# Routing a group one iteration earlier in a fused convolution, attention and expert kernel

## What was changed

The group's fc1 and fc2 move from the section with the scores to the section with the keys of the same iteration. Router, picks and places move from the next iteration to the section with the scores of this one, so the row scatters of a group follow there. With that the iterations with tiles become five (a group of stage d exists only in the first of them, which routes two groups). The first four do 9, 10, 10 and 10 tiles; the fifth does two, then the rest. In a burst POOL issues results one tile later, and row scatters are listed ahead of them. VectorE's side work in the bursts is placed after single products instead of after whole tiles. The rounds of the schedule stay (9, 8, 8, 8, 8, 8 and 22 tiles). The core of the diff (orders of ScalarE, waits on banks and the first iteration's own order cut):

```diff
+BURST_TILES = [(4, 5), (5, 5), (5, 5), (5, 5), (2, 8)]
...
             def burst(i, part, between):          # POOL
                 first, end = BURSTS[i, part]
                 for t in range(first, end):
-                    if t > first:
-                        scatter_results(t - 1)
+                    if t > first + 1:
+                        scatter_results(t - 2)
                     between(t - first)
+                scatter_results(end - 2)
                 scatter_results(end - 1)
...
                 burst(i, 0, in_first)
-                run(d, row_destinations)
-                run(d, scatter, 0, 8 if i < NG + 2 else 16)
+                if i == MIX:
+                    run(d, row_destinations)
+                    run(d, scatter, 0, 8)
+                else:
+                    run(c, row_destinations)
+                    run(c, scatter, 0, 6 if i < NG + 1 else 16)
                 burst(i, 1, in_second)
...
-                    run(d, turn_wtok)             # TensorE, ahead of the first burst
+                    run(c, turn_n2)
                     turn_results(BURSTS[i - 1, 1][1] - 1)
                     run(b, turn_n1, 0)
-                run(b, turn_n1, 1)
-                run(d, router)
-                run(b, rotate)
-                run(a, pair_means)
-                run(b, queries, 0)
-                run(c, turn_n2)
-                run(b, queries, 1)
-                run(a, pair_variances)
-                run(b, bucket_sums)
-                run(b, turn_pooled)
-                run(b, keys)
-                run(b, values)
-                turn_rows(BURSTS[i, 0][0])
+                    run(b, turn_n1, 1)
+                    run(c, fc1, 0)
+                    run(b, rotate)
+                    run(a, pair_means)
+                    run(b, queries, 0)
+                    run(c, fc1, 1)
+                    run(b, queries, 1)
+                    run(a, pair_variances)
+                    run(b, bucket_sums)
+                    run(c, fc2, 0)
+                    run(b, turn_pooled)
+                    run(c, fc2, 1)
+                    run(b, keys)
+                    turn_rows(BURSTS[i, 0][0])
+                    run(b, values)
                 burst(i, 0)
                 run(b, scores, 0)
                 turn_results(BURSTS[i, 0][1] - 1)
+                run(d, places)
+                run(c, turn_wtok)
                 run(b, scores, 1)
+                run(c, router)
+                run(b, scores, 2)
                 run(a, convolution, 0)
-                run(b, scores, 2)
+                run(b, scores, 3)
                 run(a, convolution, 1)
-                run(b, scores, 3)
-                run(d, places)
                 run(b, turn_prob, 0)
                 run(b, turn_prob, 1)
-                run(c, fc1, 0)
                 run(b, attend, 0)
                 run(b, attend, 1)
                 run(b, turn_prob, 2)
                 run(b, turn_prob, 3)
-                run(c, fc1, 1)
+                run(c, places)
                 run(b, attend, 2)
                 run(b, attend, 3)
                 turn_rows(BURSTS[i, 1][0])
-                run(c, fc2)
                 burst(i, 1)
...
                 run(b, centre_scores, 0)          # VectorE, between the bursts
+                run(c, centre_logits)
                 run(b, centre_scores, 1)
                 run(b, centre_scores, 2)
+                run(c, first_pick)
                 run(b, centre_scores, 3)
-                run(d, row_places)
-                if i == NG + 2:
-                    run(d, schedule)
+                run(c, second_pick)
+                run(b, attended, 0)
                 run(a, centre1)
-                run(b, attended, 0)
+                run(c, row_places)
+                if i == NG + 1:
+                    run(c, schedule)
                 run(b, attended, 1)
-                run(c, centre3)
                 burst(i, 1, in_second)
...
-    for i in range(MIX, NG + 3):
+    for i in range(MIX, NG + 2):
         groups = stages(i)
         groups.pop("e", None)
+        if i > MIX:
+            groups.pop("d", None)
         iteration(i, **groups)
```

More of the change, by code:

```diff
@@ L566, in iteration @@
                 run(d, scatter, 0, 5)
-                if last:
-                    run(d, scatter, 5, 11)
-                else:
+                if not last:
                     run(c, rstd3)
                 run(a, token_sum)
-                run(a, unit_sum)
+                if not last:
+                    run(a, unit_sum)
             def mixed_iteration(i, a=None, b=None, c=None, d=None):
@@ L576, in mixed_iteration @@
                     run(c, residual)
+                    scatter(MIX - 4, 5, 3)
                     run(d, rstd3)
+                    scatter(MIX - 4, 8, 2)
                     run(c, rstd2)
-                run(a, group_rstd)
+                    run(a, group_rstd)
+                    scatter(MIX - 4, 10, 6)
+                    run(b, unit_sum)
+                else:
+                    run(a, group_rstd)
+                    if i == MIX + 1:
+                        scatter(MIX - 2, 8, 8)
                 def in_first(k):
-                    pass
+                    if k == 0:
+                        run(c, rstd3)
                 def in_second(k):
@@ L586, in in_second @@
                         run(a, token_rstd)
-                        run(c, rstd3)
                     if k == 1:
                         run(b, rstd2)
-                    if i < NG + 2:
-                        run(d, scatter, 8 + 2 * k, 2 if k < 4 else 0)
-                    if k == 3:
                         run(b, residual)
+                    if i == MIX:
+                        if k < 2:
+                            run(d, scatter, 8 + 4 * k, 4)
+                        if k == 2:
+                            run(c, row_destinations)
+                        if k == 2 or k == 3:
+                            run(c, scatter, 4 * k - 8, 4)
+                    elif i < NG + 1 and k < 4:
+                        run(c, scatter, 6 + 3 * k if k < 2 else 8 + 2 * k, 3 if k < 2 else 2)
+                    if k == 2:
                         run(a, token_sum)
@@ L744, in fc1 @@
                 if a == 0:
-                    wait(pe, pos_read, c)
+                    wait(pe, pos_read, c - 1 if c + 2 == MIX else c)
+                    if c + 2 > MIX:
+                        pe.wait_ge(ysum_ready, 2 * BURSTS[c + 1, 1][1])
                 for par in range(2):
@@ L751, in fc1, with fc2 @@
                         .then_inc(fc1_ready, 1)
-            def fc2(c):
+            def fc2(c, h):
                 pe.wait_ge(hid_ready, 4 * c + 4)
-                for q in range(NJ // 2):
+                for q in range(2 * h, 2 * h + 2):
                     for par in range(2):
@@ L762, in fc2 @@
                                       start=a == 0, stop=a == 1)
-                last.then_inc(y_ready, 1)
+                if h == 1:
+                    last.then_inc(y_ready, 1)
             def turn_wtok(d):
@@ L783, in places @@
                 pe.wait_ge(passed_ready, d + 1)
+                wait(pe, pos_read, d)
                 if d + 3 >= MIX:
-                    pe.wait_ge(ysum_ready, 2 * BURSTS[d + 3, 0][1])
+                    pe.wait_ge(ysum_ready, 2 * BURSTS[max(d + 2, MIX), 0][1])
                 bank = bk7
@@ L812, in banks_free @@
                     pe.wait_ge(kblk_ready, min(i, NG))
-                    pe.wait_ge(n2t_ready, min(i - 1, NG))
-                    pe.wait_ge(lsub_ready, i - 2)
+                    pe.wait_ge(hid_ready, 4 * (i - 1))
+                if q == 2 and part == 1:
+                    pe.wait_ge(lsub_ready, i - 1)
                 if q == 0 and part == 1:
@@ L825, in y_banks_free @@
                     pe.wait_ge(gvar_ready, 2 * min(i + 1, NG))
-                    pe.wait_ge(t2_ready, i - 2)
-                    pe.wait_ge(pos_read, i - 3)
+                    pe.wait_ge(t2_ready, i - 1)
                 else:
                     pe.wait_ge(tok_ready, min(i + 1, NG))
-                    pe.wait_ge(t2_ready, min(i - 1, NG))
-                    pe.wait_ge(pos_read, i - 2)
+                    pe.wait_ge(pos_read, i - 1)
             def up(t, q):
@@ L919, in mixed_iteration @@
                     run(c, attend, 3)
+                    run(b, turn_n1, 1)
+                    run(a, pair_means)
+                    run(b, rotate)
+                    run(b, queries, 0)
                     run(d, turn_wtok)
+                    run(b, queries, 1)
+                    run(a, pair_variances)
+                    run(d, router)
+                    run(b, bucket_sums)
[5 more added lines that the diff above has]
+                    run(c, fc1, 1)
+                    run(c, fc2, 0)
+                    run(c, fc2, 1)
+                    turn_rows(BURSTS[i, 0][0])
                 else:
-                    run(d, turn_wtok)
+                    run(c, turn_n2)
```

(153 more changed lines are left out.)

## The computation

```python
x = x + conv(gn(x))                          # depthwise 3x3, weights and pads as given
t = to_tokens(x)                             # 32 x 256 tokens x 64
y = ln(t)                                    # then attention:
y = y + softmax(q @ k.T * scale) @ v         # 32 pooled keys a head (4 hashes x 8 buckets)
y = y + gelu(ln(y) @ fc1 + b1) @ fc2 + b2
t = t + y
f = ln(t)
probs = softmax(f @ router.T)                # 8 experts
p, idx = top_k(probs, 2); p = p / sum(p)
t = t + sum_k p_k * (silu(f @ w1[e_k].T) * (f @ w3[e_k].T)) @ w2[e_k].T
```

## Where the time went without the edit

| | before |
|---|---|
| time, median of 3 (lowest to highest) | 840.74 us (839.35 to 843.68) |
| profiled execution: its time, its span | 841.85 us, 840.0 us |
| busy: PE, DVE, ACT, POOL | 77%, 56%, 44%, 44% |
| chain that ended last: PE, DVE, issue, POOL, DMA | 49%, 14%, 13%, 12%, 5% |
| mean granted TensorE clock, share of full speed | 0.865 |

### Profiler output for the unedited kernel

The page is one execution under the profiler, slowest core; times in us unless marked ns, Lnnn a source line. Parts: engine busy times, 40 slices in busy tenths (PEclk is TensorE's granted clock), DMA queues, the critical chain, the costliest instruction groups (busy, mean ns, idle before and its releaser), DMA issues.

```text
span 840.0 us, 14175 instructions
## 1 busy us (share of the span) xinstructions
PE 650.4 (77%) x4582; PEld 485.5 (58%) x4582; DVE 472.5 (56%) x1206; ACT 371.7 (44%) x715; POOL 368.6 (44%) x378
## 2 busy tenths in 40 slices
PE   2587989780889868987899778947893886999960
PEld 2465868560668646775577556735572554777740
DVE  2355678681275855676576645644371753566545
ACT  1144546450365536544655454524442442554530
POOL 2213144767025581557255625371545372443450
PEclk9676969595599998999799978987796997999995
DMA  2000000113132223401430144014413474555418
GB/s 82 0 14 13 1 14 13 33 64 97 47 102 89 73 79 99 126 27 54 149 122 25 58 151 123 23 58 145 136 51 95 128 194 132 151 171 165 151 40 300
DMA packets 46618, 75.51 MB, mean 90 GB/s; under 512 B 7488, under 2 KB 30048, under 8 KB 46544
## 3 DMA queue, kind: packets, MB, share of 16 engines
q1 hardware_dynamic: 35600, 57.67, 22.9%
q0 software_dynamic: 8640, 12.74, 4.6%
q10 hardware_dynamic: 2304, 4.20, 1.3%
HBM read 58.56 MB, written 16.47 MB: 89 GB/s over the span
## 4 chain that ended last, share of the span: by engine, by line
PE 49%; DVE 14%; issue 13%; POOL 12%; DMA 5%; ACT 4%; SPq 2%; POOLq 0%; ACTq 0%; DVEq 0%
PE bk L845 18%; PE bk L858 8%; POOL expert_rows L536 5%; PE bk L727 3%; PE bk L760 3%; DVE units L1476 2%; POOL expert_results L544 2%; PE bk L701 2%; PE bk L636 2%; PE bk L801 2%; PE bk L750 2%; PE bk L865 2%; DMA srow<-expert_results 2%; POOL rr L491 1%; DMA xin<-expert_rows 1%
## 5 line engine op out<-in xcount | busy, mean ns | idle before, releaser
L544 POOL DMA_INDIRECT expert_results<-yout,xin x142 | 142.1, 1001 | 230.4 <-DVE yout L1487 199.9
L845 PE MATMUL bk<-xs,wbuf 64*128 64x256 f32 x1704 | 216.0, 402 | 17.7 <-ACT xs L1070 9.8
L1476 DVE TENSOR_TENSOR units<-bk,silu 128x512 f32<-128x512 f32 x213 | 142.7, 688 | 128.7 <-ACT silu L1081 126.1
L845 PEld LDWEIGHTS bk<-xs,wbuf 64*128 64x128 f32 x1704 | 170.3, 197 | 59.0 <-issue 25.4
L1081 ACT ACTIVATE silu<-bk 128x512 f32<-128x512 f32 x213 | 126.0, 597 | 106.3 <-PE bk L845 106.2
L536 POOL DMA_INDIRECT expert_rows<-srow,pos x128 | 127.4, 995 | 58.1 <-issue 36.4
L858 PE MATMUL bk<-units,wbuf 128*64 128x256 f32 x852 | 108.9, 391 | 3.6 <-DVE yout L1487 3.6
L858 PEld LDWEIGHTS bk<-units,wbuf 128*64 128x64 f32 x852 | 55.3, 137 | 37.1 <-issue 12.3
L1075 ACT ACTIVATE ysb<-bk 128x256 f32<-128x256 f32 x71 | 27.3, 384 | 94.2 <-PE bk L858 94.2
L801 PE MATMUL bk<-const,xin 128*128 128x128 f32 x142 | 32.6, 314 | 46.4 <-DMA xin<-expert_rows 42.7
L491 POOL TENSOR_TENSOR rr<-vare,c_mhalf 128x16 f32<-128x16 f32 x8 | 24.6, 3075 | 82.8 <-DVE vare L1269 82.8
(11 more groups left out here) (192 smaller groups left out, 984.7 us busy)
## 6 DMA issues: line engine op xcount, KB each, us to landing
wbuf<-in_weights SPq DMA_DIRECT2D x71, 576.0 KB, 3.9
xin<-expert_rows SPq DMA_DIRECT2D x71, 130.0 KB, 3.3
expert_results<-yout,xin POOLq DMA_INDIRECT x142, 3.1
xg<-in_x SPq DMA_DIRECT2D x8, 256.0 KB, 2.8
expert_rows<-srow,pos POOLq DMA_INDIRECT x128, 2.4
srow<-expert_results SPq DMA_DIRECT2D x8, 256.0 KB, 5.3
srow<-expert_results ACTq DMA_DIRECT2D x8, 256.0 KB, 6.2
out<-hid ACTq DMA_DIRECT2D x8, 256.0 KB, 5.5
```

What stands on the lines that cost most here:

```text
L544: g.indirect_dma_start(results[:, :], bass.IndirectOffsetOnAxis(ap=xin[:, t % X_SLOTS, h, ROW - 1:ROW].bitcast(U32), axis=0), yout[:, t % ...
L845: last = mm(bank[:, ch * MT:(ch + 1) * MT], wbuf[part, t % W_SLOTS, at:at + P], xs[part, t % 2, :], start=True, stop=True)
L1476: tt(units[:, t % 2, q, :], h3_ps[q], silu[:, q, :], ALU.mult).then_inc(unit_ready, 1)
```

## Expected

TensorE was taken to set the time, through its own work and waits for rows. Removing 34, 13.90 and some 6 us and adding about 5 and 2 us gave about -47 us: 794 us, range 781 to 813.

## Timing with the edit

The edit saved 5.7% of the run time.

| | before | after |
|---|---|---|
| time, median (lowest to highest) | 840.05 us (838.23 to 843.68), 4 runs | 792.33 us (788.39 to 796.03), 4 runs |
| span of the profiled execution | 840.0 us | 787.8 us |
| mean granted TensorE clock | 0.865 | 0.897 |

The changed kernel takes 0.9426 of the time of before (95% interval 0.9363 to 0.9489), 48 us less by the medians.

The account below looks back on a forecast made before the run.

Parts of the forecast that it names:

- the sixth iteration's 34 us outside its tiles: Sixth iteration: eight tiles (38 us) in 72.7 us leave about 34 us of no tile work, counted as removed.
- the wait of 13.90 us in the fifth: Fifth iteration: TensorE's 13.90 us wait for the first tile's rows, counted as removed because tiles run further behind the scatters.
- Some 6 us of smaller row waits and slow first tiles elsewhere: Outside the fifth iteration's wait and the sixth iteration: smaller row waits and slow first tiles, some 6 us, counted as removed.
- the 2 us added for router and picks: Last iteration: router and picks between the bursts, about 10 us with no tile, partly covered by the old wait; 2 counted.
- 10 us without a tile in the last iteration: Last iteration: router and both picks between the bursts with nothing beside them, about 10 us with no tile.
- before the last round eight tiles instead of six follow the places, which hides nearly all of the 10.78 us: Before the last round: eight tiles after the places add 9.5 us of cover, hiding nearly all of the 10.78 us wait.
- in the first iteration fc1, gelu and fc2 stand ahead of the tiles, about 5 us: First iteration: fc1, gelu and fc2 ahead of the tiles, estimated to add about 5 us.
- The strongest way to the other side: VectorE stalls attention by 12 us or more each iteration, POOL delays buffer-freeing result scatters: about 850 us; slower given 0.05.

## Looking back

### Why the prediction was right in its size, and where two steps missed

The main cause of the measured 48 us is that TensorE no longer waits at the start of an iteration for rows that had only just been scattered. Before, it waited 42.7 us for rows in five places, 31.9 us of it at the start of four iterations and 10.8 us at the last round; after, only the one at the last round is left, 8.2 us. With the old six iterations and the old places of fc and router, and only seven tiles an iteration instead of eight or nine, so that tiles run further behind the scatters, the kernel took 802.58 us, 40 us less than before. The other way it is shown for one place: when the first row load of iterations two to five of the changed kernel was made to wait for the newest group's rows as well, a row wait of 22.4 us came back in the second iteration and the kernel took 809.74 us. In the later iterations nothing came back, so there the earlier scatters alone would do.

The prediction called two things removed: the sixth iteration's 34 us outside its tiles, and the wait of 13.90 us in the fifth. Both went. Before, these two iterations had 39 and 34 us of other time; the one iteration that stands for them now has 82.9 us with ten tiles, so 35 us. But most of that is the row waits, not the iteration: with six iterations kept and tiles further behind, the two had 25 and 18 us. Against these 43 us, taking the iteration away is worth about 9 us; that it is the missing iteration itself was argued from the windows, not tried alone.

"Some 6 us of smaller row waits and slow first tiles elsewhere" was too small. The three iterations in the middle (second to fourth) lost 15 us outside their tiles. In the third iteration of the kernel after, the section with the keys takes 15.4 us from its first turn to the first tile, with fc1 and fc2 in it, where before it took 17.8 us without them, 2.0 us of it a row wait. The section with the scores takes 16.9 us instead of 20.7 us, with router and places in fc's stead. The granted clock of that iteration is 1.00 instead of 0.94. How much belongs to each of these was not taken apart.

That the total came so close is in part luck, since the terms missed in opposite ways. For the last two iterations the prediction counted 46 us (34 and 13.90 us, less the 2 us added for router and picks); by the windows it was 38 us, short by about the 8.21 us of row wait that stayed. The middle gave 15 us where 6 us were counted, and the first iteration cost 0.6 us where 5 us were counted.

The prediction's 10 us without a tile in the last iteration, for router and picks between the bursts, was right: from the turn of the tokens at 591.54 us to the next tile at 601.75 us it is 10.2 us. The timeline of VectorE in the kernel after shows the chain, a step every 0.25 us:

```profile
597.28 0.22 DVE L1452 TENSOR_REDUCE pk<-prest 128x8 f32<-128x64 f32 x1
597.53 0.22 DVE L1453 TENSOR_TENSOR peq<-prest,pk 128x64 f32<-128x64 f32 x1
597.79 0.22 DVE L1454 TENSOR_TENSOR peq<-peq,const 128x64 f32<-128x64 f32 x1
```

The first step that failed: "before the last round eight tiles instead of six follow the places, which hides nearly all of the 10.78 us". The wait only fell to 8.21 us. It was read as a wait for the last row scatters, but it ends a chain on SyncE: a weight slot comes free, then nine pad stores are issued in 9.7 us, then the rows are loaded. That chain starts when the tile four before is done, so more tiles ahead of it hide nothing. In the old pipeline with tiles further behind the scatters twelve tiles followed the places, and the wait was still 9.2 us; in the kernel before the nine stores stood there too and took 10.56 us. With the nine stores spread over the three tiles before, the kernel took 781.64 us, some 10 us less than the changed kernel. The page "DMA: Bandwidth & Descriptors" of the Trainium skill (section Anatomy of one DMA — SWDGE (gpsimd) path) says that a wait on a semaphore is done by the issuing sequencer before dispatch, not by the DMA engines. The trace agrees: while SyncE went through the stores and waited for them to land, the row load behind them stood 12.8 us, though its rows were there.

The second: "in the first iteration fc1, gelu and fc2 stand ahead of the tiles, about 5 us". The first tile begins at 221.3 us, 6 us sooner than before (227.3 us), with all of that ahead of it. The order of the last ramp iteration had held up a sum and two reciprocal square roots on POOL behind eleven row scatters, and the statistics on VectorE came late; the change moves both. Moving the scatters alone gave 839.99 us, the same time as before; that the two together bring the 6 us was not tried. The first iteration then took 78.8 us instead of 72.1 us, with waits of 4.45 us in its scores and 3.11 us in a tile for VectorE, which now routes two groups there. So start and length nearly cancel, 0.6 us in all, and the cost lies in another place than was said.

The strongest way to the other side, VectorE holding up the attention section by 12 us in every iteration, did not come: TensorE's largest wait there was 4.45 us, in the first iteration. Nor did POOL hold up row loads by late result scatters: SyncE waited for result scatters only ahead of the sums at the end, 21.6 us before and after.

### What to carry to other kernels

Where a consumer stands still for data that a scatter has just written, give it older work first: two to six tiles of distance were worth 40 us here with no other change. Before a wait is put down to the transfer named at its end, follow the issuing queue's own list: the store or slot that the queue worked on just before can be what counts; here nine stores were worth some 10 us. When a step is moved ahead on one engine, look at what stands before it on the engine that feeds it, or its wait only changes place.

### What the runs showed of the hardware

Nine stores from SyncE, 130 KB apiece and eight of them to addresses read from registers, took 9.68 us to issue, 1.1 us each, and the queue did nothing else in that time. The row scatters on POOL, 128 rows of 520 bytes each, went out every 1.26 us. The `up` of the last round's first tile took 3.94 us behind the wait of 8.21 us, and 2.86 us in the run whose pad stores were spread.
